# Second attention: where ScalarE empties the work bank among a slot's four exponentials

## Chip, cores and metric

One Trainium2 chip; the kernel runs on one of its cores. The metric is the device time of one execution in microseconds (us). PE is TensorE, DVE is VectorE, ACT is ScalarE, POOL is GpSimd.

## The reference, cut to what matters

Two layers, each a cross-attention and a mixture of experts. The change lies in the cross-attention of the second layer: 4 batch entries of 512 tokens (128 wide), a context of 154 rows (96 wide), 16 heads of width 8. A ReLU layer of 256 follows it.

```python
q = (x @ Wq + bq).reshape(B, N, NUM_HEADS, HEAD_DIM)
k = (y @ Wk + bk).reshape(B, M, NUM_HEADS, HEAD_DIM)
v = (y @ Wv + bv).reshape(B, M, NUM_HEADS, HEAD_DIM)
scale = 1.0 / np.sqrt(HEAD_DIM)
scores = jnp.einsum('bnhd,bmhd->bhnm', q, k) * scale
attn = jax.nn.softmax(scores, axis=-1)
out = jnp.einsum('bhnm,bmhd->bnhd', attn, v).reshape(B, N, IMAGE_DIM)
h = jax.nn.relu(out @ W1 + b1)
return h @ W2 + b2
```

Ahead of it stands a layer norm, behind it a residual sum, another layer norm and the logits of the second mixture's gate.

## The kernel before

The program is written by hand for each engine, with semaphores between them. The second attention (`attention1_*`) takes the four batch entries as chunks 0 to 3. A chunk has 16 **slots** (g, i): 4 groups by 4 heads. A slot is one head for all 512 tokens, in four token tiles t of 128. Per slot, each engine does this, in the order of its own instruction list:

- PE: `score` for the head one slot ahead (four matmuls, L1948, one token tile in each bank half; two sets of two banks in turn, `scores[i % 2]`); the value mix of an earlier group (L1975, L1982); four transposes of the normalized probabilities of one group back (`turn_head`, L1961); and then the slot's **events**.
- DVE: `scan` (two maxima, L1801, each for two token tiles), `recip` of the slot before (L1806), the copies of transposed probabilities out of PSUM (`turn_out`, L1812), then its part of the events of the slot before.
- ACT: four exponentials (L1722), one per token tile, each with its sum read out behind it; and its part of the events of the slot before.
- POOL: the products of probabilities and reciprocals (L1595, L1596), keys of the next chunk, square roots.

An event is a small product for this chunk, the chunk before or the chunk after, which PE writes into one PSUM bank, `work1` (the work bank), at the end of a slot. The bank holds one event at a time: PE starts the next one when the bank has been emptied (`work1_free`). The table `layer1_slots` sets the slots. With a chunk ahead and one behind these are: Q3 in (0,0); K0 and K1 in (0,1) and (0,2); W1a and V in (1,1); W1b and VR in (1,2); W2 in (1,3); XN in (2,2); LT in (2,3); Q0, Q1, Q2 in (3,0) to (3,2); LTT in (3,3). Chunk 0 has none of W1a, W1b, W2, XN, LT, LTT; chunk 3 has none of K0, K1, Q0, Q1, Q2.

- Q0 to Q3, a query product: ACT rounds it into `q1` (L1671), and then DVE adds the remainder for the lower half (L1773), which frees the bank.
- K0, K1, keys: ACT copies them (L1675), and behind slot (0,3) rounds them (`keys_hi`, L1700).
- W1a, W1b, the ReLU layer: ACT (L1693). PE needs W1a emptied for V, and W1b for VR (values, L1911 and L1914, copied by ACT at L1679 and L1687) and W2 (L1922). Their input is `mix_out` (L1704), which ACT does behind slot (1,0).
- W2: DVE adds it to the tokens (L1778) and then takes the layer norm's statistics.
- XN, the normalized tokens: ACT rounds them (L1695), DVE takes the remainder (L1786), and PE's LT needs both.
- LT, LTT (gate logits): DVE alone.

On ACT the events of a slot are taken up within the next slot's loop over t, by `use`, at one fixed t (L1727). Two exponentials share one wait, for one of DVE's maxima; behind the second and the fourth `probs1_ready` is raised, on which PE's score two slots on (same banks) and DVE's `recip` wait.

Of the kernel before, what the change touches and what calls it, by code (L numbers as in the profile page):

```python
# [36 lines left out]
NT = SEQ // P  # L37
# [101 lines left out]
def layer1_slots(post, nxt):  # L139

    return {
        (0, 0): ["Q3"], (0, 1): ["K0"] * nxt, (0, 2): ["K1"] * nxt, (0, 3): [],
        (1, 0): [], (1, 1): ["W1a"] * post + ["V"], (1, 2): ["W1b"] * post + ["VR"], (1, 3): ["W2"] * post,
        (2, 0): [], (2, 1): [], (2, 2): ["XN"] * post, (2, 3): ["LT"] * post,
        (3, 0): ["Q0"] * nxt, (3, 1): ["Q1"] * nxt, (3, 2): ["Q2"] * nxt, (3, 3): ["LTT"] * post,
    }
# [11 lines left out]
def program(nc, a, out):  # L161
# [8 lines left out]
    with stack:  # L170
# [1374 lines left out]
        def uses1_before(b):  # L1545

            if isinstance(b, int) and b == 0:
                return n_first
            if isinstance(b, int) and b == BATCH:
                return n_first + n_one + n_each * (BATCH - 2) + n_last  # L1550
            return (b - 1) * n_each + (n_first + n_one)
# [102 lines left out]
        def attention1_scalar(act):  # L1654
# [42 lines left out]
            def keys_hi(written):  # L1697

                act.wait_ge(work1_free, written)
                nc.scalar.activation(khi[:], kf[:], ACT.Copy, scale=lo_rows).then_inc(khi_ready, 1)  # L1700

            def mix_out(b):
                act.wait_ge(mixed1, b + 1)
                nc.scalar.activation(att_t, acc1, ACT.Identity, bias=bv_col).then_inc(mixed1_out, 1)  # L1704
# [9 lines left out]
            def body(b, post, nxt):  # L1714
                slots, uses, before = layer1_slots(post, nxt), USES1[post, nxt], uses1_before(b)
                waiting = []
                for g in range(GROUPS):
                    for i in range(GH):
                        for t in range(NT):
                            if t % 2 == 0:  # L1720
                                act.wait_ge(scores1_scanned, 32 * b + (8 * g + 2 * i + t // 2 + 1))
                            last = nc.scalar.activation(probs1[g % 2][:, i, t, :], scores[i % 2][:, t, 0:CTX], ACT.Exp,  # L1722
                                                        bias=neg_max[g % 2][:, i, t:t + 1],
                                                        accum_out=den[g % 2][:, i, t:t + 1])
                            if t % 2:
                                last.then_inc(probs1_ready, 1)
                            if t == 1:  # L1727

                                for event in waiting:
                                    use(event, b, uses, before)  # L1730
                        waiting = slots[g, i]
                        if nxt and (g, i) == (0, 3):
                            keys_hi(before + uses["K1"])
                        if post and (g, i) == (1, 0):
                            mix_out(b - 1)
                        if not post:
                            if (g, i) == (1, 0):
                                act.wait_ge(l1_const, 4)
                            xa_ends[0]((g, i))
                for event in waiting:  # L1740
                    use(event, b, uses, before)
# [3 lines left out]
            def main(xa_end):  # L1745
                xa_ends.append(xa_end)
                chunks_flat(body)
# [830 lines left out]
```

## Time and profile before

| | |
|---|---|
| Median of 3 runs | 847.92 us (844.64 to 849.56) |
| The profiled execution's own time | 848.83 us |
| its span (first to last instruction of the program) | 847.0 us |
| busy, whole span: PE, DVE, ACT, POOL | 766.1, 601.0, 538.6, 456.7 us |
| granted TensorE clock, mean of the span | 0.961 of full speed |
| first and last exponential of the second attention | at 450.7 and 619.5 us |

Busy time is what an engine spent on instructions; what it waited for stands in brackets behind an instruction in the timeline (idle us, and the engine and line that ended the wait). Stretches with different limits are averaged in the busy shares, so a change in one stage is read from that stage's timeline.

### The profile page before, as it was taken

Reading aid. Unit: us, or ns where it says so; the run is one execution under the profiler, and the core shown is the slowest. Engines: PE = TensorE matmul, PEld = TensorE weight load, DVE = VectorE, ACT = ScalarE, POOL = GpSimd, SP = SyncE. Lnnn points to the kernel's source line nnn. Section 1 sums busy time; section 2 is a strip of 40 time slices with the busy share of each in tenths; the row PEclk is TensorE's granted clock in tenths of the full one; section 3 lists DMA queues with packets and bytes.
Section 4 is the critical chain, followed back from the end, with each engine's and each line's share of the span. In section 5 each row is a group of like instructions: output and inputs, shape, how many; then the busy total and the mean of one; then the engine's idle time right before and its main releaser. Section 6 shows DMA issues by size and latency. Waiting matters only on the chain.

```text
span 847.0 us, 13566 instructions
## 1 busy us (share of the span) xinstructions
PE 766.1 (90%) x4169; PEld 572.3 (68%) x4169; DVE 601.0 (71%) x1444; ACT 538.6 (64%) x1656; POOL 456.7 (54%) x556
## 2 busy tenths in 40 slices
PE   8998999898997988999996978788888999999997
PEld 7786676676674766777776656555556676768785
DVE  2566757758665774868767878778757995888785
ACT  1356655646643564555557886767658886778885
POOL 0335534454443674666677875665447543556464
PEclk9779999999999999999996899999999999999999
DMA  9500000200000215333250000000000002222120
GB/s 212 194 1 1 1 2 1 99 3 1 3 1 2 76 51 163 111 115 121 95 206 1 1 1 2 1 2 1 1 0 1 1 1 85 68 63 74 61 74 28
DMA packets 18785, 40.80 MB, mean 48 GB/s; under 512 B 2656, under 2 KB 9056, under 8 KB 18336
## 3 DMA queue, kind: packets, MB, share of 16 engines
q1 hardware_dynamic: 16688, 36.81, 13.3%
q10 hardware_dynamic: 2032, 3.20, 1.6%
q8 instruction: 31, 0.51, 0.3%
q14 instruction: 34, 0.28, 0.1%
HBM read 38.76 MB, written 1.25 MB: 47 GB/s over the span
## 4 chain that ended last, share of the span: by engine, by line
PE 49%; DVE 23%; ACT 10%; POOL 8%; issue 8%; DMA 1%; POOLq 0%; SPq 0%; DVEq 0%; ACTq 0%
POOL h_lo L1435 7%; PE psum L503 5%; PE psum L505 5%; PE psum L504 5%; ACT probs L1722 4%; PE psum L1070 4%; PE psum L1107 3%; PE psum L2154 2%; PE psum L1160 2%; PE psum L1086 2%; PE psum L2156 2%; PE psum L2155 2%; PE psum L1961 2%; PE psum L1078 2%; DVE neg_max L1801 2%
## 5 line engine op out<-in xcount | busy, mean ns | idle before, releaser
L1722 ACT ACTIVATE probs<-psum,neg_max 128x154 f32<-128x154 f32 x256 | 96.9, 400 | 36.1 <-DVE neg_max L1801 36.0
L1435 POOL TENSOR_TENSOR h_lo<-h,h_hi 128x512 fp32r<-128x512 f32 x68 | 87.8, 1292 | 50.8 <-ACT h_hi L1378 50.6
L680 ACT ACTIVATE probs<-psum,neg_max 128x150 f32<-128x150 f32 x256 | 95.1, 391 | 26.4 <-DVE neg_max L815 26.4
L2294 POOL TENSOR_TENSOR h_lo<-h,h_hi 128x512 fp32r<-128x512 f32 x40 | 54.1, 1353 | 57.2 <-ACT h_hi L2243 57.0
L553 POOL TENSOR_TENSOR rests<-probs,rden 128x88 f32<-128x88 f32 x64 | 21.5, 336 | 97.1 <-DVE rden L843 97.0
L2392 DVE TENSOR_TENSOR h<-psum,shares 128x512 f32<-128x512 f32 x80 | 54.0, 686 | 19.5 <-ACT psum L2233 18.3
L555 POOL TENSOR_TENSOR probs<-probs,rden 128x512 f32<-128x512 f32 x64 | 66.7, 1043 | 0.0
L1596 POOL TENSOR_TENSOR probs<-probs,rden 128x512 f32<-128x512 f32 x64 | 66.7, 1043 | 0.0
L1400 ACT ACTIVATE psum<-psum 128x512 f32<-128x512 f32 x64 | 37.2, 582 | 41.8 <-PE psum L505 41.3
L1801 DVE TENSOR_REDUCE neg_max<-psum 128x2 f32<-128x308 f32 x128 | 54.9, 471 | 12.5 <-PE psum L1948 12.2
L815 DVE TENSOR_REDUCE neg_max<-psum 128x2 f32<-128x300 f32 x128 | 54.5, 463 | 11.8 <-PE psum L505 9.4
L849 DVE COPY probs_t<-psum 128x512 f32<-128x512 f32 x64 | 43.1, 674 | 26.0 <-PE psum L1160 26.0
L1503 DVE TENSOR_TENSOR gated<-psum,shares 128x512 f32<-128x512 f32 x64 | 44.0, 688 | 24.3 <-ACT psum L1400 24.1
L503 PE MATMUL psum<-xt_bhi,w_both 128*128 (+1 forms) x136 | 56.4, 414 | 3.9 <-ACT psum L1400 2.2
L2233 ACT ACTIVATE psum<-psum,b_cols 128x512 f32<-128x512 f32 x80 | 52.6, 659 | 11.0 <-PE psum L505 9.6
L1378 ACT ACTIVATE h_hi<-h 128x512 fp32r<-128x512 f32 x68 | 42.5, 625 | 25.9 <-DVE h L1508 22.6
L2154 PE MATMUL psum<-h_hi,w2s_hi 128*128 128x512 f32 x128 | 52.4, 409 | 6.2 <-DVE h_lo L2294 3.3
L2243 ACT ACTIVATE h_hi<-h 128x512 fp32r<-128x512 f32 x80 | 49.9, 625 | 10.8 <-DVE h L2392 10.7
L1948 PE MATMUL psum<-keys,q 128*128 128x154 f32 x256 | 48.2, 310 | 7.8 <-ACT probs L1722 7.1
L1722 ACT ACTIVATION_READ_ACCUMULATOR probs<-psum,neg_max 128x1 f32 x256 | 55.3, 216 | 0.0
L504 PE MATMUL psum<-xt_blo,w_both 128*128 (+1 forms) x136 | 54.6, 401 | 0.0
L1508 DVE TENSOR_TENSOR h<-gated,psum 128x512 f32<-128x512 f32 x68 | 46.8, 688 | 10.9 <-POOL h_lo L1435 5.6
(262 smaller groups left out, 2296.1 us busy)
## 6 DMA issues: line engine op xcount, KB each, us to landing
shares<-share_dram SPq DMA_DIRECT2D x32, 512.0 KB, 3.7
shares<-share_dram SPq DMA_DIRECT2D x20, 256.0 KB, 3.5
raw<-in_w SPq DMA_DIRECT2D x2, 2048.0 KB, 11.1
raw<-in_w SPq DMA_DIRECT2D x1, 3264.0 KB, 12.9
share_first<-share_dram SPq DMA_DIRECT2D x8, 256.0 KB, 3.2
x_tok<-in_x SPq DMA_DIRECT2D x4, 256.0 KB, 15.2
act<-share_dram SPq DMA_DIRECT2D x4, 256.0 KB, 3.7
out<-x_tok SPq DMA_DIRECT2D x4, 256.0 KB, 3.1
```

The lines of the kernel that those rows point to most:

```text
L503: nc.tensor.matmul(dst, w[0], x[0], start=True, stop=False)
L504: nc.tensor.matmul(dst, w[0], x[1], start=False, stop=False)
L555: nc.gpsimd.tensor_tensor(rows[:, :, 0:MAIN], rows[:, :, 0:MAIN], r.to_broadcast([P, NT, MAIN]), ALU.mult)\
L680: last = nc.scalar.activation(probs[g % 2][:, head, t, :], scores0[t][:, h, :], ACT.Exp, bias=neg_max[g % 2][:, head, t:t + 1], accum_out= ...
L815: nc.vector.tensor_reduce(neg_max[g % 2][:, pair, t], scores0[t], AX.X, ALU.max, negate=True)\
L1435: nc.gpsimd.tensor_tensor(h0_lo[e % SPLITS][:], h0[e % 2][:], h0_hi[e % SPLITS][:].bitcast(F32), ALU.subtract)\
L1596: nc.gpsimd.tensor_tensor(rows[:, :, 0:MAIN], rows[:, :, 0:MAIN], r.to_broadcast([P, NT, MAIN]), ALU.mult)\
L1722: last = nc.scalar.activation(probs1[g % 2][:, i, t, :], scores[i % 2][:, t, 0:CTX], ACT.Exp, bias=neg_max[g % 2][:, i, t:t + 1], accum_ou ...
L1801: nc.vector.tensor_reduce(neg_max[g % 2][:, i, t], scores[i % 2][:, t, 0:CTX], AX.X, ALU.max, negate=True)\
L2154: nc.tensor.matmul(dst, w[0], h, start=start, stop=False)
L2294: engine.tensor_tensor(h1_lo[u % 4][:], src[u % 4][:], h1_hi[u % 4][:].bitcast(F32), ALU.subtract)\
L2392: nc.vector.tensor_tensor(h1[u % 4][:], act1_held[u % 2], shares1[:, e % RING1, :], ALU.mult).then_inc(h1_done, 1)
```

## The change

The test inside ACT's loop over the four token tiles goes from the second to the last: ACT empties the work bank behind the fourth exponential of a slot in place of behind the second.

```diff
                             if t % 2:
                                 last.then_inc(probs1_ready, 1)
-                            if t == 1:
+                            if t == NT - 1:
 
                                 for event in waiting:
                                     use(event, b, uses, before)
```

`NT` is 4. No instruction is added or taken away, and PE, DVE, POOL and SP keep their order. On ACT, the hidden layer and the values of chunk 1 (`xn_in` is `mix_out`, `hid_t` W1a and W1b, `v_main` V, `v_rem` VR; x4 are four exponentials in a row) read before:

```order
L1704 ACTIVATE xn_in<-psum,cols 128x512
L1722 ACTIVATE probs_1,den<-psum,neg_max 128x154 x6
L1693 ACTIVATE hid_t<-psum,cols 128x512
L1679 ACTIVATE v_main<-psum 128x16x8
L1722 ACTIVATE probs_1,den<-psum,neg_max 128x154 x4
L1693 ACTIVATE hid_t<-psum,cols 128x512
L1687 ACTIVATE v_rem<-psum 32x4x8 x4
L1722 ACTIVATE probs_1,den<-psum,neg_max 128x154 x2
```

and with the change:

```order
L1704 ACTIVATE xn_in<-psum,cols 128x512
L1722 ACTIVATE probs_1,den<-psum,neg_max 128x154 x8
L1693 ACTIVATE hid_t<-psum,cols 128x512
L1679 ACTIVATE v_main<-psum 128x16x8
L1722 ACTIVATE probs_1,den<-psum,neg_max 128x154 x4
L1693 ACTIVATE hid_t<-psum,cols 128x512
L1687 ACTIVATE v_rem<-psum 32x4x8 x4
```

W1a and W1b each have two exponentials of their slot more ahead of them, and VR has none of its slot behind it. From the XN event to the first query product ACT's list reads before:

```order
L1722 ACTIVATE probs_0,den<-psum,neg_max 128x154 x14
L1695 ACTIVATE xt_bhi<-psum 128x512
L1722 ACTIVATE probs_0,den<-psum,neg_max 128x154 x2
L1722 ACTIVATE probs_1,den<-psum,neg_max 128x154 x6
L1671 ACTIVATE q<-psum,cols 128x512
L1722 ACTIVATE probs_1,den<-psum,neg_max 128x154 x4
```

and with the change:

```order
L1722 ACTIVATE probs_0,den<-psum,neg_max 128x154 x16
L1695 ACTIVATE xt_bhi<-psum 128x512
L1722 ACTIVATE probs_1,den<-psum,neg_max 128x154 x8
L1671 ACTIVATE q<-psum,cols 128x512
L1722 ACTIVATE probs_1,den<-psum,neg_max 128x154 x4
```

XN and Q0 move behind two more exponentials. Between one query product and the next stand four exponentials as before, but now they are the four of one slot, and not the last two of one and the first two of the next.

## Rows read from the trace of the kernel before

**Rows 1.** Windows: us of stretch; each engine's busy us (count); TensorE's granted clock; DMA.
```profile
450.70:620.00 169.30, 141.18 (x882) 101.13 (x883) 131.52 (x335) 124.73 (x574) 111.35 (x153) 0.91 0.00 1
```

**Rows 2.** Waits, 450 to 622 us: engine, line, releaser; us in total, times, longest.
```profile
ACT probs L1722 <- DVE neg_max L1801: 36.0, 35, 2.9
...
PE psum L1948 <- ACT probs L1722: 7.1, 14, 2.1
...
DVE q L1773 <- ACT q L1671: 7.5, 13, 1.1
...
DVE rden L1806 <- ACT probs L1722: 6.7, 15, 1.0
```

**Rows 3.** Timeline at the second query product: start, length, engine, line, [idle <-releaser].
```profile
526.65 0.39 ACT L1722 ACTIVATE probs<-psum,neg_max 128x154 f32<-128x154 f32 x1 [0.59 <-DVE neg_max L1801]
...
527.39 0.69 ACT L1671 ACTIVATE q<-psum,cols 128x512 fp32r<-128x512 f32 x1
...
528.11 0.76 DVE L1773 SCALAR_TENSOR_TENSOR q<-psum,cols,q 64x512 fp32r<-64x512 f32 x1 [0.33 <-ACT q L1671]
...
529.41 0.39 ACT L1722 ACTIVATE probs<-psum,neg_max 128x154 f32<-128x154 f32 x1 [0.59 <-DVE neg_max L1801]
```

**Rows 4.** Timeline, hidden layer and values, chunk 1; the last two rows chunk 2.
```profile
502.25 0.41 ACT L1722 ACTIVATE probs<-psum,neg_max 128x154 f32<-128x154 f32 x1
...
503.84 0.46 PE L1911 MATMUL psum<-wv,ctx_cur 96*128 96x128 f32 x2 [1.52 <-ACT hid_t L1693]
...
504.52 0.86 DVE L1801 TENSOR_REDUCE neg_max<-psum 128x2 f32<-128x308 f32 x2 [1.36 <-PE psum L1948]
...
505.24 0.40 ACT L1722 ACTIVATE probs<-psum,neg_max 128x154 f32<-128x154 f32 x1
...
506.06 0.69 ACT L1693 ACTIVATE hid_t<-psum,cols 128x512 f32<-128x512 f32 x1
...
554.23 1.95 PE L1922 MATMUL psum<-w,hid_t 128*128 128x128 f32 x16
...
556.28 0.69 DVE L1778 TENSOR_TENSOR x_tok<-psum,x_tok 128x512 f32<-128x512 f32 x1 [0.27 <-PE psum L1922]
```

**Rows 5.** Timeline, first query product of chunks 1 and 2.
```profile
523.27 0.39 ACT L1722 ACTIVATE probs<-psum,neg_max 128x154 f32<-128x154 f32 x1 [1.03 <-DVE neg_max L1801]
...
524.62 0.69 ACT L1671 ACTIVATE q<-psum,cols 128x512 fp32r<-128x512 f32 x1 [0.50 <-PE psum L505]
...
568.92 0.39 ACT L1722 ACTIVATE probs<-psum,neg_max 128x154 f32<-128x154 f32 x1 [1.03 <-DVE neg_max L1801]
...
571.19 0.69 ACT L1671 ACTIVATE q<-psum,cols 128x512 fp32r<-128x512 f32 x1 [1.41 <-PE psum L505]
```

**Rows 6.** Timeline, fourth query product of chunk 0.
```profile
452.93 0.71 ACT L1671 ACTIVATE q<-psum,cols 128x512 fp32r<-128x512 f32 x1
...
456.13 0.39 ACT L1722 ACTIVATE probs<-psum,neg_max 128x154 f32<-128x154 f32 x1 [1.75 <-DVE neg_max L1801]
```

**Rows 7.** Windows of 4 us, columns as in rows 1: chunk 0, normalized tokens, keys, hidden layer.
```profile
456.00:460.00 4.00, 3.06 (x15) 2.85 (x15) 2.12 (x8) 3.87 (x19) 2.72 (x4) 0.50 0.00 0
...
516.00:520.00 4.00, 2.86 (x15) 2.47 (x16) 3.52 (x10) 3.40 (x17) 2.72 (x4) 0.79 0.02 6
...
540.00:544.00 4.00, 3.11 (x24) 2.56 (x28) 3.20 (x9) 4.00 (x19) 2.87 (x5) 1.00 0.00 0
...
548.00:552.00 4.00, 2.18 (x12) 1.38 (x12) 2.37 (x6) 3.36 (x16) 3.64 (x6) 1.00 0.00 0
```

**Rows 8.** Timeline, the mix's copy behind the keys, chunk 1.
```profile
545.88 0.69 ACT L1704 ACTIVATE xn_in<-psum,cols 128x512 f32<-128x512 f32 x1 [0.82 <-PE psum L1982]
```

**Rows 9.** Timeline at the normalized tokens, chunk 1.
```profile
518.80 0.62 ACT L1695 ACTIVATE xt_bhi<-psum 128x512 fp32r<-128x512 f32 x1
...
519.53 0.69 DVE L1786 TENSOR_TENSOR xt_blo<-psum,xt_bhi 128x512 fp32r<-128x512 f32 x1 [0.48 <-ACT xt_bhi L1695]
...
520.64 0.39 ACT L1722 ACTIVATE probs<-psum,neg_max 128x154 f32<-128x154 f32 x1 [0.47 <-DVE neg_max L1801]
```

## The prediction

> **What bounds the kernel now.** I read the page for the shares, then the second attention alone. It takes 169 of 847 us, and in it PE is busy for 141.18 us, DVE 131.52 and ACT 124.73 [rows 1]. No engine is full, so its time is a matter of who waits for whom. The table of waits says that ACT's exponentials waited for DVE's maxima for 36.0 us in 35 pauses; DVE's half of a query product waited for ACT's half for 7.5 us in 13 pauses; PE's scores waited for earlier exponentials for 7.1 us, and DVE's reciprocals for exponentials for 6.7 us [rows 2]. The first two belong together, and the timeline shows how. At 526.65 the first exponential of a slot starts; two of them take 0.74 us; at 527.39 ACT takes up the query product; DVE, already waiting (0.33 us), takes its half at 528.11 for 0.76 us; behind it in DVE's list stand the maxima of the next slot, and 0.54 us after 528.87 the next slot's first exponential starts, 529.41, after ACT had waited 0.59 us [rows 3]. That is a ring of 2.76 us: two exponentials, ACT's half, DVE's half, a maximum. The other two exponentials, which stand behind ACT's half now, run while DVE works: they are off the ring.
>
> **The change, part by part.** No instruction comes or goes; each emptying moves behind two more exponentials, and these take 0.74 us [rows 3]. What this is worth hangs on what else the emptying, or the next maxima, would have waited for. The trace of before does not show the new order, so each event has two ends: nothing (the two exponentials are hidden under another wait), and 0.74 us. A gain is the second rival's matter.
>
> *Q1 and Q2, chunks 0 to 2: six events.* The next maxima stand behind DVE's half of the product, and the next exponentials behind the maxima. With the change four exponentials lie in the ring in place of two: 2.76 + 0.74 = 3.50 us. The product is not late: at 527.39 ACT did not wait for it (no bracket) with two exponentials ahead, and with four it comes later still. The second maximum of a slot is there 0.43 us (half of a pair's 0.86 [rows 4]) after the first, so the third exponential does not wait. I take the upper end: 6 x 0.74 = 4.4 us.
>
> *Q0 and Q3.* Here ACT waits for PE's product today: 0.50 us at 524.62, 1.41 us at 571.19 [rows 5]. The two exponentials fill this wait. Four from 523.27 end at 523.27 + 1.48 = 524.75, 0.13 us late; four from 568.92 end at 570.40, ahead of 571.19, and cost nothing. For the three Q0 I take 0.2 us together, and for Q3 of chunks 1 to 3, which stand alike, 0.3. Q3 of chunk 0 had no wait on ACT [rows 6], and DVE's next maxima came so late that ACT waited 1.75 us for them at 456.13 [rows 6]; it gives the full 0.74. Together 1.2 us.
>
> *K0, K1 and the rounding of keys.* Where the keys are emptied ACT is busy for 4.00 of 4 us [rows 7]; its order does not matter as long as its list stays full, and its copy of the mix behind them waits 0.82 us for PE's product [rows 8], which hides a small delay. Nothing; were that cover gone, 2 x 0.74 in each of chunks 0 to 2 would be 4.4 us.
>
> *W1a with V, W1b with VR, chunks 1 to 3.* PE already waits 1.52 us for ACT to empty W1a before V may start, and behind V in PE's list stand the next slot's scores, whose maxima wait 1.36 us [rows 4]. With the change ACT takes W1a at 502.25 + 1.48 = 503.73, 0.74 later; V, the scores and the maxima follow 0.74 later, 504.52 becoming 505.26; a maximum later (0.54) the next exponential starts at 505.80. It started at 505.24, because two exponentials filled part of that time: 0.56 us late. W1b then stands behind four exponentials: 505.80 + 1.48 = 507.28 in place of 506.06 [rows 4], 1.22 late. VR and W2 follow on PE, and DVE's sum of W2, which waits for PE even now (0.27 us), heads the layer norm that keeps DVE from the next maxima [rows 4]. So W1b's 1.22 us, which holds the 0.56, reaches the end: 3 x 1.22 = 3.7 us.
>
> *XN, chunks 1 to 3.* ACT's rounding at 518.80 has no wait ahead of it; DVE waits 0.48 us for it, and ACT then 0.47 us for DVE's maximum [rows 9]. Same ring, 0.74 each: 2.2 us.
>
> *Sum.* 4.4 + 1.2 + 3.7 + 2.2 = 11.5 us. The profiled execution's 848.83 becomes 860.3; it stands 0.9 above the median of the runs shown, so the forecast is 859.4. The two ends: 0, and with the full 0.74 for 13 Q and 3 XN and twice 0.74 for each of 3 hidden layers 9.6 + 2.2 + 4.4 = 16.2 us.
>
> *A rule against this sum.* PE has the most busy time in the stage [rows 1], and the change gives PE nothing more to do. The Trainium skill (Perfetto Trace Analysis, "Identifying the Most-Contended Engine") says that a kernel improves through its engine of highest occupancy, and itself warns that matmul busy time is a poor measure of it; by occupancy alone the sum would be 0, and by the ring [rows 3] it is 11.5. I hold with the row, and keep the other as the first rival.
>
> **The rivals.**
> 1. *No change.* If PE's list set the pace, ACT could be 0.74 us late unseen, as at 571.19, where it waits 1.41 us for PE anyway [rows 5]. Time 848. Against it: in the Q, XN and W stretches the last wait ahead of the exponentials is for DVE, and DVE's is for ACT [rows 3, 9], or PE's own is for ACT [rows 4]. Chance 0.10.
> 2. *Faster.* With the emptying out of their way, the third and fourth exponential end up to 0.69 us earlier (the length of ACT's half [rows 3]), and PE's scores two slots on, which write the same banks, and DVE's reciprocals can start sooner. Their waits for exponentials are 7.1 and 6.7 us [rows 2], largely the same time seen twice; at best 7.1 us come back: 840.8. It decides where a slot's maxima wait for scores and not behind DVE's half of an event. Against it: the next exponential starts 0.54 us after DVE's half ends [rows 3], one maximum of 0.43 and little more, so the scores were there. Chance 0.05.
> 3. *A lower TensorE clock on top.* PE's pauses grow: that at V from 1.52 to some 2.3 us. Today the granted clock is at its lower level (0.50, 1.2 GHz) at 456 to 460 us, and for part of 516 to 520 (0.79); in the hidden layer's stretch, where PE was busy for 2.18 of 4 us, it held 1.00 [rows 7]. If it fell there, W2's 1.95 us of matmuls [rows 4] would double: 3 x 1.95 = 5.9 us more, 865.3. The Trainium skill (TensorE: Matmul & The Clock Gate, "HAM oscillation") says that waits between bursts of matmuls drop the clock again and again; the trace has such a fall by 456 us and none at 548, where PE's pauses are longest. Chance 0.18.
>
> **How the numbers follow.** The forecast has 0.67, with 855 to 862 as its own range. About 0.5% (4.2 us) is what a measurement of this kernel can tell from no change. Faster: rival 2, 0.05. Same: rival 1, 0.10. Slower: forecast and rival 3, 0.85. The range goes from 852.3, where only Q1 and Q2 count (848.83 + 4.4 - 0.9), to 866, just over rival 3, which is past the full price of every event (16.2, 864.1).
>
> **What would show it.** In the profile after: between the query products Q1 and Q2 3.50 us from one slot's first exponential to the next, not 2.76; DVE's wait for ACT's half there near 1.1 us, not 0.33; PE's wait ahead of V near 2.3 us, not 1.52; DVE's wait at XN near 1.2 us, not 0.48; ACT no longer waiting 0.50 us for PE at the first query product; the stage some 11 us longer and all other stages as they were. Wrong it would be if ACT's total wait for maxima stayed at 36.0 us, or if the stage grew while these waits did not, which would point to the clock.

## The result, and the profile after

The change makes the kernel slower: a median of 861.94 us (857.49 to 864.20, 4 runs) beside 847.72 us (844.64 to 849.56, 4 runs) of the kernel before on the same chip, a ratio of 1.0167 [1.0131, 1.0203]. A second set of runs, reported below as `after_again`, gave 864.59 us beside 846.99, 1.0217 [1.018, 1.0255]. The forecast was 859.4, in a range of 852.3 to 866. Medians are of all runs; the ratios leave out one run (860.41 us, of `w_late`) that took over 1.5% longer than the fastest of its kernel.

The profiled execution took 864.2 us, its span is 862.4 with a mean granted clock of 0.950. It has the work of before, and the same four engines. From the page of the profile after:

```profile
span 862.4 us, 13566 instructions
...
PE 773.2 (90%) x4169; PEld 574.1 (67%) x4169; DVE 599.9 (70%) x1444; ACT 537.9 (62%) x1656; POOL 456.0 (53%) x556
```

DVE, ACT and POOL are busy as long as before, to 1.1 us. PE is busy for 7 us more with the same instructions (766.1 before): its matmuls ran at the lower clock for a larger part of the span. So there are two things to find, waits and clock.

From the table of waits of the profile after, the second attention and the drain behind it (446 to 637 us; engine, line, releaser; us in total, times, longest):

```profile
ACT probs L1722 <- DVE neg_max L1801: 51.5, 36, 4.7
...
DVE q L1773 <- ACT q L1671: 14.5, 13, 1.9
...
PE psum L1911 <- ACT hid_t L1693: 6.8, 3, 2.3
PE psum L1948 <- ACT probs L1722: 6.2, 13, 1.8
...
DVE xt_blo L1786 <- ACT xt_bhi L1695: 3.6, 3, 1.2
...
DVE rden L1806 <- ACT probs L1722: 3.0, 8, 0.6
```

ACT's wait for maxima grew from 36.0 to 51.5 us, DVE's for ACT's half of a query product from 7.5 to 14.5 [rows 2]. The waits that the second rival wanted back did shrink, 7.1 to 6.2 and 6.7 to 3.0, and the kernel is slower all the same.

The timeline after, at the second query product of chunk 1 (start, length, engine, line, [idle <-releaser]):

```profile
530.35 0.39 ACT L1722 ACTIVATE probs<-psum,neg_max 128x154 f32<-128x154 f32 x1 [1.34 <-DVE neg_max L1801]
...
531.82 0.69 ACT L1671 ACTIVATE q<-psum,cols 128x512 fp32r<-128x512 f32 x1
532.55 0.76 DVE L1773 SCALAR_TENSOR_TENSOR q<-psum,cols,q 64x512 fp32r<-64x512 f32 x1 [1.06 <-ACT q L1671]
...
533.85 0.39 ACT L1722 ACTIVATE probs<-psum,neg_max 128x154 f32<-128x154 f32 x1 [1.33 <-DVE neg_max L1801]
```

From one first exponential to the next it is 3.50 us in place of 2.76 [rows 3]. ACT takes the product 1.47 us after the first exponential (0.74 before), DVE waits 1.06 us for it (0.33), and ACT then stands idle for 1.33 us (0.59): the two exponentials that it did while DVE worked are now done before.

At the normalized tokens of chunk 1, the timeline after:

```profile
521.00 0.63 ACT L1695 ACTIVATE xt_bhi<-psum 128x512 fp32r<-128x512 f32 x1
521.74 0.69 DVE L1786 TENSOR_TENSOR xt_blo<-psum,xt_bhi 128x512 fp32r<-128x512 f32 x1 [1.22 <-ACT xt_bhi L1695]
...
522.85 0.39 ACT L1722 ACTIVATE probs<-psum,neg_max 128x154 f32<-128x154 f32 x1 [1.21 <-DVE neg_max L1801]
```

DVE's wait goes from 0.48 to 1.22, ACT's from 0.47 to 1.21 [rows 9]: 0.74 each.

At the hidden layer and the values of chunk 1, the timeline after and two windows of it (us; busy us of PE, PEld, DVE, ACT and POOL with counts; granted clock; DMA):

```profile
502.52 0.46 PE L1911 MATMUL psum<-wv,ctx_cur 96*128 96x128 f32 x2 [2.25 <-ACT hid_t L1693]
...
503.72 0.39 ACT L1722 ACTIVATE probs<-psum,neg_max 128x154 f32<-128x154 f32 x1 [0.42 <-DVE neg_max L1801]
...
503.98 1.91 PE L1918 MATMUL psum<-xn_in,w 128*128 128x512 f32 x2
...
505.93 0.69 ACT L1693 ACTIVATE hid_t<-psum,cols 128x512 f32<-128x512 f32 x1 [0.62 <-PE psum L1918]
```

```profile
500.00:504.00 4.00, 1.75 (x12) 1.51 (x12) 1.60 (x6) 2.94 (x13) 3.22 (x4) 0.92 0.00 0
504.00:508.00 4.00, 3.22 (x15) 1.26 (x14) 0.84 (x3) 2.57 (x13) 2.53 (x3) 0.50 0.00 0
```

PE's pause ahead of V is 2.25 us in place of 1.52 [rows 4], as was to be expected. But the product of W1b behind it took 1.91 us (1.02 in the profile of before), at a granted clock that fell to 0.50, the lower level (1.2 GHz); and now ACT waits 0.62 us for it.

**What each slot adds.** A stage of 64 slots, of which a few are touched, is read best by slots. Of each slot I took the start of its first exponential, counted from the stage's first one, less the same number of before; the step from one slot to the next is what that slot added. In us, `after` and `after_again` being two executions of the changed kernel (c1 to c3 are chunks):

| slots behind | predicted | after | after_again |
|---|---|---|---|
| Q1, c0 to c2 | 0.74 each | 0.75, 0.74, 0.73 | 0.75, 0.75, 0.73 |
| Q2, c0 to c2 | 0.74 each | 0.73, 1.36, 0.75 | 0.73, 0.74, 0.75 |
| Q0, c0 to c2 | 0.2 together | 0.05, 1.49, -0.79 | 0.06, 0.13, 0.76 |
| Q3, c0 | 0.74 | 0.73 | 0.74 |
| Q3, c1 to c3 | 0.3 together | 1.25, 1.91, 1.56 | 0.06, 1.59, 0.16 |
| K0 and K1, c0 | 0 | 0.11 | 0.28 |
| K0 and K1, c1 and c2 | 0 | -0.24 each | -0.24 each |
| V and VR, c0 | no term | -1.60 | -1.65 |
| W1a to VR, c1 | 1.22 | 3.54 | 1.22 |
| W1a to VR, c2 | 1.22 | 2.38 | 2.38 |
| W1a to VR, c3 | 1.22 | 2.23 | 2.39 |
| XN, c1 to c3 | 0.74 each | 0.73, 0.73, 0.74 | 0.73, 0.73, 0.74 |
| no event: last two slots of c3 | 0 | -0.92 | 1.33 |

The stage is 18.75 us longer in the profile after, 15.67 in the second. Where a row differs by more than 0.2 us between the two executions of one and the same program, the clock differed. The profile of before has stretches at the lower level of its own, so a step can also be what the clock took from that profile: the -0.79 and the -0.92 stand in or just behind such stretches (566.1 to 569.5 and 610.5 to 613.9 us). Another lasts until 470.5 us, over the first of the slots of V and VR in chunk 0. `xn_late`, which empties V and VR where the kernel before does, takes 1.01 us less than before in these slots, at a clock of 1.00. The other 0.6 us of that row come with the change. The stages ahead of it, which are unchanged, took 3.83 us less in the profile after than in that of before, so they vary by as much.

### The profile page after: what moved, and what is told of

Its sections match the earlier page's. It is cut to its first block, busy times and chain, and to the rows that moved or that the text cites. A ratio compares the mean times of both kernels' runs of the same rounds, so it can differ in the third digit from the quotient of the medians.

```text
span 862.4 us, 13566 instructions
## 1 busy us (share of the span) xinstructions
PE 773.2 (90%) x4169; PEld 574.1 (67%) x4169; DVE 599.9 (70%) x1444; ACT 537.9 (62%) x1656; POOL 456.0 (53%) x556
## 3 DMA queue, kind: packets, MB, share of 16 engines
HBM read 38.76 MB, written 1.25 MB: 46 GB/s over the span
## 4 chain that ended last, share of the span: by engine, by line
PE 46%; DVE 23%; ACT 12%; POOL 8%; issue 8%; DMA 2%; SPq 1%; POOLq 0%; DVEq 0%; ACTq 0%
POOL h_lo L1435 6%; ACT probs L1722 5%; PE psum L503 5%; PE psum L505 5%; PE psum L504 5%; PE psum L1070 4%; PE psum L1107 3%; DVE neg_max L1801 2%; PE psum L2154 2%; PE psum L1160 2%; DMA x_tok<-in_x 2%; PE psum L2155 2%; PE psum L2156 2%; PE psum L1086 2%; PE psum L1078 2%
## 5 line engine op out<-in xcount | busy, mean ns | idle before, releaser
L1722 ACT ACTIVATE probs<-psum,neg_max 128x154 f32<-128x154 f32 x256 | 95.8, 396 | 51.7 <-DVE neg_max L1801 51.5
L1595 POOL TENSOR_TENSOR rests<-probs,rden 128x104 f32<-128x104 f32 x64 | 22.9, 358 | 70.3 <-DVE rden L1806 69.7
L2233 ACT ACTIVATE psum<-psum,b_cols 128x512 f32<-128x512 f32 x80 | 52.6, 658 | 11.5 <-PE psum L505 10.0
L1722 ACT ACTIVATION_READ_ACCUMULATOR probs<-psum,neg_max 128x1 f32 x256 | 54.4, 213 | 0.0
L503 PE MATMUL psum<-xt_bhi,w1s_hi 128*128 128x512 f32 x128 | 53.2, 416 | 1.3 <-ACT psum L2233 1.3
L680 ACT ACTIVATION_READ_ACCUMULATOR probs<-psum,neg_max 128x1 f32 x256 | 54.4, 212 | 0.0
```

Of the source, the lines that this page charges most:

```text
L503: nc.tensor.matmul(dst, w[0], x[0], start=True, stop=False)
L680: last = nc.scalar.activation(probs[g % 2][:, head, t, :], scores0[t][:, h, :], ACT.Exp, bias=neg_max[g % 2][:, head, t:t + 1], accum_out= ...
L2233: nc.scalar.activation(dst, up1[u % 4], ACT.Gelu_apprx_tanh, bias=b1_cols[:, u:u + 1]).then_inc(gelu_done, 1)
```

## Experiments

All are the kernel before with an edit, save `after_again`, which is the changed one itself; each ran beside the kernel before. Most edits replace the test on t in ACT's body by one for each event:

```diff
-                            if t == 1:
-
-                                for event in waiting:
+                            for event in waiting:
+                                if t == (EXPR):
                                     use(event, b, uses, before)
```

**The change in four parts.** EXPR is `3 if event[0] == "Q" else 1` in `q_late`, `3 if event in ("W1a", "V", "W1b", "VR") else 1` in `w_late`, `3 if event == "XN" else 1` in `xn_late`, and `3 if event[0] == "K" else 1` in `k_late`.

> Only Q0 to Q3 are emptied behind the fourth exponential, all other events behind the second. Ring theory: Q1 and Q2 each add 0.74 us in chunks 0 to 2 (4.4), Q3 of chunk 0 adds 0.74, the other Q0 and Q3 0.1 each: 5.6 us, 853.3 against 847.7 (ratio 1.0066), and the slot starts shift at Q1, Q2 by 0.74 and nowhere else. Clock theory (the lower clock makes most of the 14 us, wherever PE's pauses grow): slot starts shift at Q by less than 0.74, and mostly in stretches with a granted clock under 1.00. If PE's list set the pace: no change.

> Only W1a, V, W1b and VR are emptied behind the fourth exponential. Ring theory: 1.2 us in each of chunks 1 to 3, of which 0.56 shows at the first slot after W1a and the rest by the slot behind W2: 3.7 us, 851.4 (ratio 1.0043). Clock theory: more than 1.2 us a chunk, the excess in slots where the granted clock is under 1.00. PE's pace: no change.

> Only XN is emptied behind the fourth exponential. Ring theory: 0.74 us in each of chunks 1 to 3, 2.2 us, 849.9 (ratio 1.0026). PE's pace: no change. Clock theory: as the ring theory plus up to 1 us a chunk, since the clock dips there already before.

> Only K0 and K1 are emptied behind the fourth exponential. Ring theory: ACT is full there and its order does not matter, 0 to 0.2 us, 847.9 (ratio 1.000). If every emptying costs two exponentials wherever it stands: 6 x 0.74 = 4.4 us, 852.1 (1.005).

| | median us | before | ratio |
|---|---|---|---|
| q_late | 858.56 (6 runs) | 847.95 | 1.0136 [1.0096, 1.0177] |
| w_late | 851.65 (12) | 847.95 | 1.0043 [1.0017, 1.0070] |
| xn_late | 849.70 (12) | 847.95 | 1.0025 [0.9998, 1.0051] |
| k_late | 846.71 (12) | 847.95 | 0.9972 [0.9945, 0.9999] |

The four add up to 1.76%, beside 1.67% and 2.17% of the whole change; with intervals of 0.3 to 0.4% on each part this fits a plain sum and does not prove one. The slots say more: each part's steps at the full clock stand where they stand in the whole. XN's interval holds 1.000, so its time alone shows nothing, but its slots add 0.73 or 0.74 in each chunk.

By slots `q_late` has what was expected where the clock held (0.73 or 0.74 for five of the six Q1 and Q2, 0.05 and 0.13 for Q0 of chunks 0 and 1, 0.73 for Q3 of chunk 0). In time it missed, 858.56 us against 853.3: its mean clock over the runs is 0.951 beside 0.961 of before, and in its profile one Q2 adds 1.36, Q0 of chunk 2 1.39 and Q3 of chunks 1 and 3 0.67 and 1.91 us, each in a slot with a granted clock of 0.59 to 0.68. `k_late`'s median is 1.24 us lower, but its slots add up to some -0.2 (below); its runs have a mean clock of 0.9635 beside 0.9610 of those of before, so most of this gain is not the change's.

The median of `w_late` is what was expected, in part by luck: in its profile the hidden layers add 2.05 to 2.35 us each and not 1.2, and V and VR of chunk 0 give back 0.6. The product of W1b is slow in it too, in the timeline and the window of chunk 1 (its line numbers are one lower):

```profile
496.24 0.46 PE L1910 MATMUL psum<-wv,ctx_cur 96*128 96x128 f32 x2 [2.26 <-ACT hid_t L1693]
...
497.80 1.92 PE L1917 MATMUL psum<-xn_in,w 128*128 128x512 f32 x2
...
499.75 0.69 ACT L1693 ACTIVATE hid_t<-psum,cols 128x512 f32<-128x512 f32 x1 [0.73 <-PE psum L1917]
```

```profile
495.00:499.00 4.00, 2.76 (x12) 1.93 (x12) 1.64 (x4) 2.94 (x14) 2.98 (x4) 0.74 0.00 0
```

**How far the emptying stands down the list.** EXPR is `2` in `third`, `0` in `first`.

> All events are emptied behind the third exponential. Ring theory: each term by one exponential, 0.37, in place of two: Q1 and Q2 2.2, Q3 of chunk 0 0.4, XN 1.1, hidden layer 3 x 0.6 = 1.8, other Q0 and Q3 nothing: 5.5 us and a clock part of at most 3, 853 to 856.5 (ratio 1.006 to 1.010). If the cost came from crossing the second pair's wait, it would be the whole 14 us or none.

> All events are emptied behind the first exponential. Ring theory: one exponential less in the ring: Q1 and Q2 -2.2, Q3 of chunk 0 -0.4, XN -1.1, W1a -0.4 a chunk until W1b's product is late: -4 to -5 us, 843 to 844 (ratio 0.995), unless PE's product is late for Q1 and Q2, which would show as a wait of ACT for PE there. If the second place was already hidden by PE's products: 848.

`third`: 857.81 us beside 847.59, 1.0100 [1.0054, 1.0147], a little above the 853 to 856.5 that were expected. Where the clock held, its steps are half of those of the change (0.38 and 0.37 for Q1 and Q2, 0.36 to 0.37 for XN), and the hidden layer's are 0.46 a chunk (0.6 expected); one Q2 (0.99), Q0 of chunk 2 (1.35) and Q3 of chunks 1 and 3 (1.39 and 1.91) stand at a clock of 0.55 to 0.79. `first`: 843.31 beside 847.59, 0.9955 [0.9931, 0.9979], as expected, by steps of the other sign (-0.36 for each hidden layer, -0.37 or -0.38 for each XN). The ring of the query products is 2.52 us there, in the timeline of `first`:

```profile
523.13 0.39 ACT L1722 ACTIVATE probs<-psum,neg_max 128x154 f32<-128x154 f32 x1 [0.22 <-DVE neg_max L1800]
...
523.63 0.69 ACT L1671 ACTIVATE q<-psum,cols 128x512 fp32r<-128x512 f32 x1
...
524.36 0.76 DVE L1772 SCALAR_TENSOR_TENSOR q<-psum,cols,q 64x512 fp32r<-64x512 f32 x1
...
525.65 0.39 ACT L1722 ACTIVATE probs<-psum,neg_max 128x154 f32<-128x154 f32 x1 [0.22 <-DVE neg_max L1800]
```

It is 0.24 shorter than before, not a whole exponential (0.37), because ACT is now ready 0.13 us before it takes up the product. With one, two, three and four exponentials ahead of the emptying the ring is 2.52, 2.76, 3.13 and 3.50 us: the second adds 0.24 and each further one its 0.37.

**The clock, with PE's pauses filled.** Both kernels with filling compute more than the reference asks for: matmuls on PE whose results nothing reads, put into the pauses ahead of V, VR and (not in `w_late_fill`) Q1 and Q2. `after_fill` has them on top of the changed kernel (EXPR `3`), `before_fill` on top of the kernel before (EXPR `1`).

```diff
+                            if event in ("V", "VR", "Q1", "Q2") and not (event[0] == "V" and not post):
+                                pe.wait_ge(turned1_out, 20 * b + 5 * (g - 1) + i)
+                                for _ in range({"V": 5, "VR": 3}.get(event, 4)):
+                                    nc.tensor.matmul(turn[(5 * (g - 1) + i - 1) % 2], wq1[0][:, 0, :], row(xt_a[0], 0),
+                                                     start=True, stop=True)
                             use(event, b, uses, before)
```

> The changed kernel, and PE does matmuls that nobody reads in its pauses: 5 ahead of V, 3 ahead of VR, 4 each ahead of Q1 and Q2, into the transpose bank that DVE has copied last. Theory (ring of 11.5 us plus a lower clock behind PE's longer pauses): the granted clock stays at 1.00 in the stretches with V, W1b and VR, the product of W1b takes 1.0 us and not 1.9, and a hidden layer costs 1.2 us a chunk and not 2.0 to 2.4; the time lies between 855 and 861, below the changed kernel's 861.9. If the clock has no part in it: 862 or more, the filling only adds.

> The kernel before with the same filling. Theory: the clock was at 1.00 at V and at the query products already, so 847 to 849; its pauses ahead of Q1 and Q2 (0.94 us) just hold the four matmuls. If the filling itself delays what follows: 849 to 852.

`after_fill`: 862.04 us beside 847.59, 1.0157 [1.0123, 1.0192]. The expectation of a lower median missed. In the stretches that it was made for it did as meant: the hidden layer's slots add 1.19 to 1.21 us in all three chunks, at a granted clock of 1.00, and Q3 of chunks 1 to 3 adds 0.07, 0.16 and 0.15. But Q0 adds 2.22 and 1.31 us in chunks 1 and 2, where the clock falls at the normalized tokens. `before_fill`: 851.90 beside 847.59, 1.0058 [1.0027, 1.0088], the second of its two expected ranges. Here the filling costs time of its own, 0.59 us behind each Q1, where four matmuls don't fit into the pause; two of its Q3 add 1.59 us at a granted clock of 0.73 and 0.74.

**The hidden layer alone with filling, and the changed kernel once more.** `w_late_fill` is `w_late` with the filling ahead of V and VR only; `after_again` is the changed kernel.

> As the run with W1a, V, W1b and VR alone behind the fourth exponential, with unread matmuls in PE's pauses ahead of V (5) and VR (3). Theory: the clock stays at 1.00 there and each hidden layer costs the ring's 1.2 us (0.53, 0, 0.69 at three slots) and not 2.0 to 2.4: 848 to 851.5, and 2.5 to 3.5 us less in these slots than in the run without filling. If the excess over 1.2 us is not the clock: 2.0 to 2.4 a chunk again.

> The changed kernel once more, for a second profile and more runs. If the ring is fixed and the clock varies: the slot starts shift by the same 0.73 at Q1, Q2 and XN and by 0.53 at the first slot behind W1a, while the steps at W1b and behind Q2 and Q3, where the clock fell in the first profile, come out different; the runs' times go up as their mean granted clock goes down. If all of it is fixed by the order: the same steps everywhere. Time 857 to 864 either way.

`w_late_fill`: 853.18 us beside 846.99, 1.0074 [1.0048, 1.0101], above the 848 to 851.5 that were expected. In its timeline PE's pause ahead of V is 1.11 us, W1b's product takes 1.02, and the window shows the full clock:

```profile
502.57 0.46 PE L1910 MATMUL psum<-wv,ctx_cur 96*128 96x128 f32 x2 [1.11 <-ACT hid_t L1693]
...
503.72 1.02 PE L1917 MATMUL psum<-xn_in,w 128*128 128x512 f32 x2
...
505.24 0.70 ACT L1693 ACTIVATE hid_t<-psum,cols 128x512 f32<-128x512 f32 x1
```

```profile
500.00:504.00 4.00, 2.89 (x17) 2.13 (x16) 1.59 (x5) 2.94 (x13) 3.27 (x4) 1.00 0.00 0
```

All three chunks of that profile add 1.19 to 1.20 us, against 2.05 to 2.35 of `w_late`'s. The median of the runs is not below that of `w_late` (851.65); the intervals of the two ratios overlap. So the filling held the clock where it stood, and the time of the whole did not gain by it.

`after_again` (864.59 us, just above the 857 to 864 expected) gives the other half of the test without any filling. In chunk 1 of its profile the pause ahead of V was as long as in the profile after, and the clock held:

```profile
501.78 0.46 PE L1911 MATMUL psum<-wv,ctx_cur 96*128 96x128 f32 x2 [2.26 <-ACT hid_t L1693]
...
502.94 1.02 PE L1918 MATMUL psum<-xn_in,w 128*128 128x512 f32 x2
...
504.45 0.70 ACT L1693 ACTIVATE hid_t<-psum,cols 128x512 f32<-128x512 f32 x1
```

```profile
500.00:504.00 4.00, 2.18 (x12) 1.38 (x12) 1.89 (x5) 2.94 (x14) 2.99 (x5) 1.00 0.00 0
504.00:508.00 4.00, 2.80 (x30) 2.60 (x31) 1.95 (x5) 3.34 (x17) 2.95 (x4) 1.00 0.00 0
```

There the chunk added 1.22 us, the number of the prediction. In its chunks 2 and 3 W1b's product took 1.68 and 1.75 us, and they added 2.38 and 2.39.

**A version that goes the other way.** `ahead` puts W1a, V and XN ahead of the slot's exponentials, K behind the fourth, and all others behind the first:

```diff
+                        for event in waiting:
+                            if event in ("W1a", "V", "XN"):
+                                use(event, b, uses, before)
                         for t in range(NT):
...
-                            if t == 1:
-
-                                for event in waiting:
+                            for event in waiting:
+                                if t == (-1 if event in ("W1a", "V", "XN") else 3 if event[0] == "K" else 0):
                                     use(event, b, uses, before)
```

> W1a, V and XN are emptied ahead of the first exponential of a slot, K0 and K1 behind the fourth, all others behind the first. Ring theory, against the run with all behind the first: XN another 0.37 a chunk (1.1), W1a 0.3 a chunk (0.9), the keys 0.24 in chunks 1 and 2 (0.5): 2.5 us less, 840.8 (ratio 0.992 to the kernel before). If PE's products are late for them, ACT waits ahead of the exponentials and it is 843 to 846.

842.12 us beside 846.99, 0.9943 [0.9918, 0.9968]: faster than both kernels, not to be told from `first`, and short of the 840.8 that the ring gave. XN adds -0.58 us in place of -0.38 (-0.75 expected) and the keys of chunks 1 and 2 -0.24 a pair, but W1a had nothing to gain: taken up ahead of the exponentials it makes ACT wait for PE, +1.61 us in one slot and -1.52 in the next.

## Why it came out so, step by step

**The ring (right).** Four exponentials in place of two lie between a product and its emptying, and the third and fourth, which had run beside DVE, now run before it. The change cost 0.73 to 0.75 us for each Q1 and Q2 (the profiles of `after` and `q_late` have one each of 1.36, at the lower clock), and the series 2.52, 2.76, 3.13, 3.50 over the four places shows that at these products it is the exponentials in the ring that cost.

**Q0 and Q3 (right in kind).** Where ACT waited for PE's product, the two exponentials went into that wait: in `after_again` Q0 of chunk 1 adds 0.13 us, and the 0.50 us of [rows 5] is gone; Q3 of chunks 1 and 3 adds 0.06 and 0.16; Q3 of chunk 0, which had no wait, the full 0.74. In the profile after, Q0 of chunk 1 adds 1.49 us; the time is PE's, at the lower clock, and ACT waits for it again.

**Keys, and V and VR of chunk 0 (missed, small).** I had put the keys at nothing; they give back 0.24 us in each of chunks 1 and 2 and cost 0.1 to 0.3 in chunk 0. `k_late` alone shows +0.23 in one slot and -0.47 in the next. The copy of the mix, which waited 0.82 us for PE's product [rows 8], waits 0.45 at the same place in the timeline of `k_late`:

```profile
545.60 0.69 ACT L1704 ACTIVATE xn_in<-psum,cols 128x512 f32<-128x512 f32 x1 [0.45 <-PE psum L1981]
```

The exponentials ahead of the keys end sooner, and by the order of the lists so do the reciprocals, the transposes and the mix. That fits the second rival's mechanism, at a place where it reaches the end; at the query products those waits shrink off the path. V and VR of chunk 0, which have no hidden layer with them, have no term in the prediction. Emptied behind the fourth exponential they give back 0.6 us: those slots of `w_late` are that much shorter than those of `xn_late`, both at a clock of 1.00. Why was not tested. The prediction calls 16.2 us the full price of every event, but that sum leaves out the 4.4 that it names for the keys; with them it would be 20.6 us or 868.5, past the end of the range.

**Hidden layer (right at the full clock).** 1.22 us for a chunk was forecast; 1.22 is what `after_again` adds in chunk 1, and 1.19 to 1.21 `after_fill` and `w_late_fill` in all three of theirs. Its first slot adds 0.53 to 0.55 there (0.56 forecast).

**XN (right).** 0.73 or 0.74 in each chunk of each of these profiles, and 849.70 us for `xn_late` alone where 2.2 us were expected.

**Sum and clock (the step that missed).** With the steps at the full clock the sum is 4.4 + 0.2 + 1.1 + 3 x 1.21 + 2.2 - 0.3 (keys) - 0.6 (V and VR of chunk 0) = 10.6 us, beside 11.5 forecast. The medians rose by 14.2 and 17.6. The sign "some 11 us" for the stage missed as well, with 18.75 and 15.67 in the two profiles. What is left I put down to TensorE's clock, which the forecast had held as it was; so it is partly luck that the first median, 861.94, lies within the 855 to 862 of the forecast, and the second, 864.59, does not. The runs of the kernel before show how time and clock go together: over the 73 that stand beside my kernels, on three chips, the mean is 847.38 us at a mean clock of 0.9619, and a straight line through them falls by 6.3 us for each 0.01 (correlation -0.88). The ten runs of the changed kernel have 863.33 us at 0.9538. Of the difference, 15.95 us, 0.81 x 6.3 = 5.1 us belong to the lower clock and 10.8 to the rest, close to the sum of the slots. This split is an estimate, since the line is of one kernel and takes the clock wherever it fell; the changed kernel's own ten runs fall by 4.3 us for each 0.01, by which it would be 3.5 and 12.5.

The third rival had this, at a chance of 0.18, and the result lies between it and the forecast. Its place was wrong. It had W2 double from 1.95 us; in the profile after W2's 48 matmuls are busy for 6.0 us, 2.0 a chunk. What slowed was the product before it, W1b's, from 1.02 to as much as 1.91 us, with the transposes ahead of it, and stretches around the query products. W1b's product shows well what PE had done before the clock fell. With pauses of 1.52 us ahead of V (the kernel before) and of 1.89 (`third`) it took 1.02 us in three chunks of three each; with 2.25 or 2.26 (`after`, `after_again`, `w_late`) it took 1.59 to 1.92 in 8 of 9; with the filling, where the pauses were 1.09 to 1.11, 1.02 in 6 of 6. The Trainium skill (TensorE: Matmul & The Clock Gate, "HAM oscillation") says that waits between bursts of matmuls drop the clock again and again, and these nine stretches agree, save one.

**No change, and the most-contended engine (refuted).** PE is the busiest engine of the stage and got no work from this change. The Trainium skill (Perfetto Trace Analysis, "Identifying the Most-Contended Engine") says to optimize the engine of highest occupancy first; that a change which gives this engine no work costs nothing was what rival 1 made of it. The runs differ from that reading: some 11 us at an equal clock, mostly in waits for an emptying on an engine that is busy for 62% of the span.

**What stays open.** It is open why the filling, which held the clock in the hidden layer's stretches in both profiles, did not lower the medians: time was lost at other places (Q0 behind XN in `after_fill`), but for `w_late_fill` the profile, of 848.52 us, is one of the fastest of twelve runs, and where the slower ones lost time was not seen. Their times go with the clock (0.953 to 0.968 over the twelve, correlation -0.96), and the mean clock is hardly above that of `w_late` (0.9607 and 0.9598), so over the whole execution the filling gave little of it back. It is open too why one pause of 2.26 us out of nine left the clock alone, and what lowers it at the query products: a longer pause is not shown to be the cause there, since `k_late` and `before_fill`, which empty their query products where the kernel before does, also have a Q3 of 1.59 to 1.61 us in chunk 2, at a granted clock of 0.74 or 0.75.

## What to carry to other kernels

Where a buffer of one holder goes from engine to engine, follow it once around and count what stands inside the ring; an instruction put there costs its whole length even on an engine with much idle time, and one that is taken out gives it back, up to the point where the emptying waits for the product itself. Put such an emptying as early as its product is ready (choosing the place event by event, as in `ahead`, was not to be told in time from one place for all, as in `first`): filling a wait that exists anyway is free, filling one that doesn't is not. A longer pause of TensorE may cost more than its length, so leave room above the sum for the clock, and look for it at the matmuls right behind the pause.

## What was not expected of the hardware

Two executions of one program differed at the same place by the clock alone: with a pause of 2.25 or 2.26 us ahead of it, the same pair of matmuls took 1.91 us in one and 1.02 in the other, and the chunk 2.3 us more or less (3.54 and 1.22). And the time of a run went with its mean granted clock: over the 73 runs of the kernel before it lay between 0.957 and 0.971, the times between 841.38 and 853.30 us, and the correlation of -0.88 means that some 77% of their scatter goes with the clock (0.88 squared).
